# Selective scan: du x B kept in PSUM, a 512-wide scan, and the work ahead of it split by chunk

**Profiler page.** How to read it: one execution, slowest core, us unless ns; L and a number is a source line. 1 busy time by engine, 2 the same in 40 slices (tenths; PEclk the granted TensorE clock), 3 DMA queues, 4 the chain that set the end, 5 groups by cost and what they waited for, 6 DMA issues and landing times. The chain is left out here.

```text
span 1085.9 us, 14460 instructions; the slowest of 8 cores (1069.0 to 1085.9 us)
## 1 busy us (share of the span) xinstructions
PE 903.7 (83%) x4470; PEld 613.3 (56%) x4470; DVE 736.5 (68%) x1880; ACT 549.6 (51%) x1337; POOL 382.3 (35%) x482
## 2 busy tenths in 40 slices
PE   5999687878878778998888986665768998999888
PEld 3666465656656556666665851222325885666577
DVE  4777577777777746777647355999996415477642
ACT  2566477787777743666314126444430151577633
POOL 1445334344343431545112021677673114310020
PEclk9999699999999988999998877689888899589989
DMA  8100000000000000000000000000003000000000
GB/s 275 40 1 2 1 1 30 29 31 1 30 30 30 1 1 1 1 1 1 1 1 1 1 1 0 0 1 0 0 1 151 5 2 1 1 2 2 2 1 20
DMA packets 6556, 18.91 MB, mean 17 GB/s; under 512 B 336, under 2 KB 4688, under 8 KB 6352
## 3 DMA queue, kind: packets, MB, share of 16 engines
q1 hardware_dynamic: 6480, 17.98, 5.0%
HBM read 17.46 MB, written 0.52 MB: 17 GB/s over the span
## 5 line engine op out<-in xcount | busy, mean ns | idle before, releaser
L444 POOL TENSOR_TENSOR residual<-residual,arena 128x512 f32<-128x512 f32 x64 | 82.0, 1286 | 116.6 <-ACT arena L430 70.9
L1953 POOL TENSOR_TENSOR arena<-arena 128x512 f32<-128x512 f32 x64 | 102.4, 1621 | 43.6 <-ACT arena L1914 25.5
L2040 DVE TENSOR_TENSOR_SCAN arena<-arena 128x514 f32<-128x514 f32 x64 | 100.8, 1613 | 0.0
L857 POOL TENSOR_TENSOR arena<-arena 128x256 f32<-128x256 f32 x64 | 46.4, 725 | 121.7 <-ACT arena L820 58.2
L392 PEld LDWEIGHTS banks<-arena 128*128 128x128 f32 x512 | 66.4, 191 | 32.8 <-DVE arena L519 21.1
L1808 PE MATMUL banks<-arena,ident 128*128 128x512 f32 x128 | 81.3, 767 | 3.7 <-POOL arena L1953 3.7
L240 POOL TENSOR_SCALAR norm<-norm 128x4 f32<-128x4 f32 (+1 forms) x26 | 6.0, 231 | 211.5 <-DVE norm L220 211.4
L754 PE MATMUL banks<-arena 128*128 128x256 f32 x256 | 62.7, 388 | 17.3 <-ACT arena L814 17.3
L505 DVE TENSOR_SCALAR arena<-banks,w_l_ffn 128x512 f32<-128x512 f32 x64 | 48.0, 751 | 41.3 <-PE banks L383 41.3
L421 ACT ACTIVATE arena<-arena 128x512 f32<-128x512 f32 x64 | 40.3, 630 | 66.0 <-DVE arena L505 66.0
L430 ACT ACTIVATE arena<-banks,arena 128x128 f32<-128x128 f32 x256 | 71.9, 364 | 1.6 <-PE banks L392 1.6
(11 more groups left out here) (309 smaller groups left out, 2191.4 us busy)
## 6 DMA issues: line engine op xcount, KB each, us to landing
arena<-in_l_blocks SPq DMA_DIRECT2D x8, 774.5 KB, 4.6
arena<-in_l_experts SPq DMA_DIRECT2D x1, 4096.0 KB, 15.2
arena<-in_l_experts SPq DMA_DIRECT2D x1, 1920.0 KB, 15.1
w_l_attn<-in_l_attn SPq DMA_DIRECT2D x1, 770.0 KB, 16.6
w_l_ffn<-in_l_ffn SPq DMA_DIRECT2D x1, 769.0 KB, 16.0
arena<-in_l_experts SPq DMA_DIRECT2D x1, 768.0 KB, 9.1
w_l_attn<-in_l_attn SPq DMA_DIRECT2D x1, 712.0 KB, 14.2
residual<-in_x SPq DMA_DIRECT2D x1, 512.0 KB, 5.9
```

The source lines that it names most:

```text
L444: pool.tensor_tensor(self.x(n), self.x(n), self.y[self.buffer(e, n)], ALU.add).then_inc(self.done.sem, 1)
L1953: pool.tensor_tensor(by_seq(self.hc[k % 4]), self.tokens(self.h[k % 4]), by_seq(self.C[n % 2]), ALU.mult).then_inc(self.hc_ready.sem, 1)
L2040: dve.tensor_tensor_scan(self.h[k % 4], self.a[k % 8], self.bu[m], 0.0, ALU.mult, ALU.add).then_inc(self.h_ready.sem, 1)
```

**Old kernel.**

- median of 3 runs: 1101.76 us
- lowest and highest: 1087.68 and 1120.7 us
- the profiled execution's own time: 1087.68 us
- its span, slowest core (core 3): 1085.9 us
- spans of the 8 cores: 1069.0 to 1085.9 us
- busy: PE, DVE, ACT, POOL: 83%, 68%, 51%, 35%
- scan head, 638.0 to 674.5 us: DVE, ACT busy: 20.6, 19.5 us
- scan loop, 674.5 to 824.0 us: DVE, PE, POOL, ACT busy: 146.5, 97.7, 105.6, 59.0 us
- mean granted TensorE clock in head and loop: 0.77, 0.80

**Reference program.**

```python
xr = x @ w_in + b_in
xc, res = jnp.split(xr, 2, axis=-1)
u = jax.nn.silu(_causal_conv(xc, w_conv, b_conv))      # 4 taps
A = -jnp.exp(A_log)
dt, B, C = jnp.split(u @ w_x, [DTR, DTR + N], axis=-1) # 64, 16, 16
delta = jax.nn.softplus(dt @ w_dt)
deltaA = jnp.exp(delta[..., None] * A)
deltaBu = delta[..., None] * B[:, :, None, :] * u[..., None]
# over the tokens: h = deltaA * h + deltaBu
y = jnp.einsum('bldn,bln->bld', hs, C) + u * D
return y * jax.nn.silu(res) @ w_out
```

**Change tried.** VectorE writes du x B into two PSUM banks, 512 columns wide, and the scan reads it there. The decay's first column of each sequence is zero instead of a column between them; with no padding, h and the product with C are 512 wide too. The head's banks move to the Y banks to make room. The head goes by chunk of channels: separate signals for each chunk, dt projected before B and C, the convolution of the second round placed among the pieces, the softplus with ln(1 + e) formed on ScalarE by a bias of one, and the first round's du product on VectorE. The second round's subtractions run after states 0 and 2 of the first round.

```diff
-        self.a, self.bu, self.h = some(8, self.scanned), some(2, self.scanned), some(4, self.scanned)
-        self.hc, self.C = some(4), some(2)
+        self.a, self.h = some(8), some(4)
+        self.hc = some(4)
+        self.C = [self.cv[0][:, k * self.GROUP:(k + 1) * self.GROUP] for k in range(2)]
...
-    HEAD, B_BANK, C_BANK, Y = (0, 1), 2, 3, ((4, 5), (6, 7))
+
+
+    BU, B_BANK, C_BANK, Y = (0, 1), 2, 3, ((4, 5), (6, 7))
 
     XIN, RES = ((0, 1), (6, 7)), ((2, 3), (4, 5))
-    PARAMETERS = XIN
-
-
-
-    LEAD = (("parameters", 0), ("high", 0), ("rest0", 0), ("lower1", 0), ("rest1", 0), ("step", 0), ("lower2", 0),
-            ("exp", 0), ("spread", 0), ("parameters", 1), ("plus1", 0), ("log", 0), ("high", 1), ("delta", 0),
-            ("product", 0), ("rest0", 1), ("step", 1), ("decay0", 0), ("lower1", 1), ("decay1", 0), ("rest1", 1),
-            ("lower2", 1))
-    WHEN = {"exp": 2, "plus1": 3, "log": 3, "delta": 4, "product": 5}
-
-    def tokens(self, x):
-
-        return x.rearrange("p (s t) -> p s t", s=2)[:, :, 0:SEQ]
+    PARAMETERS, HEAD = XIN, Y
+
+
+
+    LEAD = (("conv0", 0), ("silu0", 0), ("conv1", 0), ("res", 0), ("silu1", 0), ("res", 1), ("low", 0), ("dt", 0),
+            ("parameters", 0), ("step", 0), ("conv0", 1), ("silu0", 1), ("high", 0), ("rest0", 0), ("lower1", 0),
+            ("conv1", 1), ("silu1", 1), ("table", 0), ("rest1", 0), ("lower2", 0), ("exp", 0), ("low", 1),
+            ("parameters", 1), ("dt", 1), ("high", 1), ("delta", 0), ("decay0", 0), ("product", 0), ("spread", 0))
+    WHEN = {"rest0": 0, "step": 0, "lower1": 1, "rest1": 2, "exp": 2, "lower2": 3, "delta": 4, "product": 5}
...
+            def low():
+                for m in range(M):
+                    pe.wait_ge(self.u_ready.sem, self.u_ready.at(r, m))
+                    i = pe.matmul(c.bank(self.PARAMETERS[r][0])[0:self.DTR, :], w["w_dt_in"][:, m * self.DTR:(m + 1) * self.DTR],
+                                  chunk(self.u[parity], m), start=m == 0, stop=m == M - 1)
+                i.then_inc(self.dt_psum.sem, 1)
+
             def parameters():
-                pe.wait_ge(self.u_ready.sem, self.u_ready.at(r))
-                pe.wait_ge(self.res_ready.sem, self.res_ready.at(r))
-                for bank, rows, name in ((0, self.DTR, "w_dt_in"), (1, self.ROWS, "w_bc")):
-                    for m in range(M):
-                        i = pe.matmul(c.bank(self.PARAMETERS[r][bank])[0:rows, :], w[name][:, m * rows:(m + 1) * rows],
-                                      self.u[parity][:, m * self.GROUP:(m + 1) * self.GROUP], start=m == 0, stop=m == M - 1)
-                i.then_inc(self.dt_psum.sem, 1)
+                for m in range(M):
+                    i = pe.matmul(c.bank(self.PARAMETERS[r][1])[0:self.ROWS, :], w["w_bc"][:, m * self.ROWS:(m + 1) * self.ROWS],
+                                  chunk(self.u[parity], m), start=m == 0, stop=m == M - 1)
+                i.then_inc(self.bc_psum.sem, 1)
 
             def step():
                 pe.wait_ge(self.dt_ready.sem, self.dt_ready.at(r))
 
-                pe.wait_ge(self.rest_ready[0].sem, self.rest_ready[0].at(r))
+                pe.wait_ge(self.res_ready.sem, self.res_ready.end(self.ROUNDS))
+                if r:
+                    pe.wait_ge(self.rest_ready[0].sem, self.rest_ready[0].at(r))
 
                 pe.wait_ge(self.main_ready.sem, self.main_ready.ago(r, 0, 1))
                 for m in range(M):
-                    i = pe.matmul(c.bank(self.HEAD[m]), w["w_dt"][:, m * P:(m + 1) * P], self.dt, start=True, stop=True)
+                    i = pe.matmul(c.bank(self.HEAD[r][m]), w["w_dt"][:, m * P:(m + 1) * P], self.dt, start=True, stop=True)
                 i.then_inc(self.z_psum.sem, 1)
 
-            return {"parameters": parameters, "step": step, "spread": lambda: spread(r, parity, 0)}
+            return {"low": low, "parameters": parameters, "step": step,
+                    "spread": lambda: spread(r, parity, 0)}
...
+            def silu(m):
+                act.wait_ge(self.conv.sem, self.conv.at(r, m * self.TW + self.TW - 1))
+                act.activation(chunk(self.u[r], m), chunk(self.cv[r], m), ACT.Silu).then_inc(self.u_ready.sem, 1)
+
+            def silu_res():
+                act.wait_ge(self.res_psum.sem, self.res_psum.at(r))
+                for m in range(M):
+                    i = act.activation(chunk(self.res[r], m), c.bank(self.RES[r][m]), ACT.Silu,
+                                       bias=w["b_in"][:, M + m:M + m + 1])
+                i.then_inc(self.res_ready.sem, 1)
+
+            def copy_dt():
                 act.wait_ge(self.dt_psum.sem, self.dt_psum.at(r))
                 act.wait_ge(self.z_psum.sem, self.z_psum.ago(r, 0, 1))
                 act.activation(self.dt, c.bank(self.PARAMETERS[r][0])[0:self.DTR, :], ACT.Copy).then_inc(self.dt_ready.sem, 1)
 
-                act.wait_ge(self.c_psum.sem, self.c_psum.ago(r, N - 1, 2 * N))
+            def table():
+                act.preload_act_table_set("natural_log_exp_and_others")
+
+            def high():
+                act.wait_ge(self.bc_psum.sem, self.bc_psum.at(r))
                 act.activation(self.parts[parity], c.bank(self.PARAMETERS[r][1])[0:self.ROWS, :], ACT.Copy).then_inc(
                     self.part_ready[0].sem, 1)
 
@@ -1881,30 +1899,31 @@
             def exp():
                 act.wait_ge(self.z_psum.sem, self.z_psum.at(r))
 
-                act.wait_ge(self.delta_ready.sem, self.delta_ready.ago(r, 0, 1))
+                act.wait_ge(self.delta_ready.sem, self.delta_ready.ago(r, 0, M))
                 for m in range(M):
-                    i = act.activation(chunk(self.e, m), c.bank(self.HEAD[m]), ACT.Abs)
-                i.then_inc(self.abs_ready.sem, 1)
-                act.wait_ge(self.abs_ready.sem, self.abs_ready.at(r))
-                act.activation(self.e, self.e, ACT.Exp, scale=-1.0).then_inc(self.exp_ready.sem, 1)
-
-            def log():
-
-                act.wait_ge(self.lost_ready.sem, self.lost_ready.at(r))
-                act.activation(self.log, self.u1, ACT.Ln).then_inc(self.log_ready.sem, 1)
-
-            return {"high": high, "lower1": lambda: lower(1), "lower2": lambda: lower(2), "exp": exp, "log": log,
-                    "decay0": lambda: decay(r, parity, 0), "decay1": lambda: decay(r, parity, 1)}
+                    act.activation(chunk(self.e, m), c.bank(self.HEAD[r][m]), ACT.Abs).then_inc(self.abs_ready.sem, 1)
+                for m in range(M):
+                    act.wait_ge(self.abs_ready.sem, self.abs_ready.at(r, m))
+                    act.activation(chunk(self.e, m), chunk(self.e, m), ACT.Exp, scale=-1.0).then_inc(self.exp_ready.sem, 1)
+                    act.wait_ge(self.exp_ready.sem, self.exp_ready.at(r, m))
+                    act.activation(chunk(self.log, m), chunk(self.e, m), ACT.Ln, bias=self.one).then_inc(
+                        self.log_ready.sem, 1)
+
+            pieces = {"silu0": lambda: silu(0), "silu1": lambda: silu(1), "res": silu_res, "dt": copy_dt, "high": high,
+                      "lower1": lambda: lower(1), "lower2": lambda: lower(2), "exp": exp}
+            if r == 0:
+                pieces.update({"table": table, "decay0": lambda: decay(r, parity, 0)})
+            return pieces
...
         def decay(r, parity, n):
-            if n == 0:
-                act.wait_ge(self.delta_ready.sem, self.delta_ready.at(r))
+            by_seq = lambda x: x.rearrange("p (s t) -> p s t", s=2)[:, :, 1:]
             for m in range(M):
                 k = M * n + m
+                if n == 0:
+                    act.wait_ge(self.delta_ready.sem, self.delta_ready.at(r, m))
 
                 act.wait_ge(self.h_ready.sem, self.h_ready.ago(r, k, 8))
-                act.activation(self.tokens(self.a[k % 8]),
-                               chunk(self.delta[parity], m).rearrange("p (s t) -> p s t", s=2), ACT.Exp,
+                act.activation(by_seq(self.a[k % 8]), by_seq(chunk(self.delta[parity], m)), ACT.Exp,
                                scale=self.A[:, m * N + n:m * N + n + 1]).then_inc(self.a_ready.sem, 1)
...
+            if n == 0 and r == 0:
+                decay(r, parity, 1)
...
-            pool.memset(xc.rearrange("p m s t -> p (m s t)"), 0.0)
-        for buffer in self.a + self.bu:
-            i = pool.memset(buffer.rearrange("p (s t) -> p s t", s=2)[:, :, SEQ:], 0.0)
+            pool.memset(xc[:, :, :, 0:self.TW - 1], 0.0)
+        pool.memset(self.one, 1.0)
+        for buffer in self.a:
+            i = pool.memset(buffer.rearrange("p (s t) -> p s t", s=2)[:, :, 0:1], 0.0)
         i.then_inc(self.pads_ready.sem, 1)
...
-                by_seq = lambda x: x.rearrange("p (s t) -> p s t", s=2)
-                pool.tensor_tensor(by_seq(self.hc[k % 4]), self.tokens(self.h[k % 4]), by_seq(self.C[n % 2]),
-                                   ALU.mult).then_inc(
```

(189 more changed lines are left out.)

**Estimate beforehand.** VectorE, never resting in the selective scan, was taken as the bound. Terms -26, -4, +1.5 and +3 sum to -25.5 us: 1062 from the profiled 1087.7 us, 1076 from the median; likeliest 1067 us, range 1050 to 1084.

**After the run.** Run time went down by 3.6%.

The changed kernel took 1070.89 us (median of 12 runs, 1051.16 to 1100.33); the kernel before took 1104.62 us in 12 runs. The ratio is 0.9641, with a 95% interval of 0.9567 to 0.9714, so it is faster by 32 to 48 us, about 40 by the middle. In some runs the cores of one die took longer at a lower granted clock, after the change in 7 of the 12, the profiled one among them; the ratio is taken over the others (1051.16 to 1066.12 us after), so it is lower than that of the two medians, 0.9695. The profiled run took 1070.3 us; its slowest core, core 1, has a span of 1068.5 us, the others 1040.4 to 1068.0 us.

The account below looks back on a forecast made before the run.

Parts of the forecast that it names:

- The scans fall to 1.165 us each, -26 us.: Scan loop: with du x B in PSUM, all 64 scans escape GpSimd contention and take 1.165 us, -26 us on VectorE's path.
- The head loses 4 us.: Ahead of the loop: dt projected first and work by chunk shorten the chain to the first product by some 4 us.
- The second round's subtractions cost 1.5 us in the loop.: Scan loop: the second round's two subtractions move in, each about the length of a product, +1.5 us.
- TensorE costs 3 us in the loop.: Scan loop: TensorE's state sums leave little room in a 3.45 us state when the clock is down, +3 us.
- The strongest way to the other side, a scan of 2.0 us from PSUM,: Scan loop: scans reading PSUM take say 2.0 us, products into PSUM slow too; 64 x 0.4 us more, about 1110 us.

**Why the prediction was right, and where its sum missed.**

The main cause of the measured time, 1104.62 us before and 1070.89 us after, is that VectorE's scans and GpSimd's multiplications no longer hold each other up: one of the scan's two operands, du x B, moved from SBUF to PSUM. With both operands in SBUF, the 64 scans took 100.8 us, a mean of 1.61 us; with du x B in PSUM 74.4 us, all of them between 1.18 and 1.22 us; the scan layer's loop went from 146.7 to 122.1 us. With du x B put back in SBUF and all else as changed, they took 103.0 us and the kernel 1103.45 us, where the kernel before took 1105.21 us beside it: no gain. With du x B in SBUF and GpSimd's multiplications cut to 64 of 512 columns, the scans took 1.23 us. The Trainium skill says the same ("SBUF — State Buffer", section "Who interferes with whom"): a VectorE instruction with two SBUF inputs contends with a GpSimd instruction that reads SBUF, and one with at most one SBUF input, outside the 2-port modes, does not. It calls this contention "an exclusive lock". The traces agree with both: a scan that began 0.08 us after a 1.27 us multiplication took 2.27 us, one that began first 1.20 us, and no scan with one operand in PSUM took over 1.22 us.

In the scan layer, the head reaches from the layer norm's first statistics to the first product du x B, the loop from there to the end of the last scan, and the tail to the next layer's first statistics. Times are medians of the 8 cores. Point by point:

- **The scans fall to 1.165 us each, -26 us.** Right: -26.4 us, and a pair of scans takes 2.32 us. The reason, contention with GpSimd over two SBUF operands, was read from the product du x B, which read one operand from PSUM and never grew beyond 0.68 us beside the same GpSimd work. With only this part on the kernel before, the loop fell from 146.7 to 119.5 us, VectorE's other instructions in it gaining a little too, and the kernel from 1105.21 to 1073.45 us (ratio 0.9721).
- **The head loses 4 us.** This step failed in size: 41.0 to 34.0 us, -7.0 us. It was argued mainly from dt being projected ahead of B and C, whose matmuls ran 5.28 us "before the dt copy could start". But in that trace they ended at 657.7 us, and ScalarE, which copies dt, was busy until 659.2 us: with the second round's gating Silus to 657.9 us, then with a table load. A wait that put B and C ahead again lengthened the head by only 0.8 us, no more than the same head differs by from run to run (medians of 33.5 to 34.7 us). With the order of the pieces alone undone the head took 36.4 us, so 2.4 us come from the order.

  The other 4.6 us come from the rest of the new head, which no run took apart; the traces with the old order show where they lie. The first convolution begins 9.35 us after the layer norm's first statistics and not 11.25 us: TensorE signals each chunk, and GpSimd, for whose zeroing of the padding ScalarE waits as well, is done with it after 7.79 us and not 9.67 us. The chain from the softplus's first instruction to the first product of the loop takes 8.1 us and not 10.7 us; of these 2.6 us, 2.1 us lie behind the softplus's last subtraction, where GpSimd's du product took 2.35 us before and VectorE's second one takes 0.69 us now. The prediction sized neither piece, didn't name the zeroing, and counted VectorE's taking over the du product as a brake.
- **The second round's subtractions cost 1.5 us in the loop.** Right: 0.66 + 0.92 = 1.58 us.
- **TensorE costs 3 us in the loop.** Too high: VectorE waited for it for 1.15 to 2.41 us. TensorE's granted clock in the loop was 0.90 or 0.91 on five cores and 0.74 to 0.88 on the three others (0.80 to 0.84 before), and the waits of 2.3 and 2.4 us fall on the two cores at 0.74 and 0.75. In the run with the old order, two cores at 0.76 and 0.77 waited 1.3 us. The clock may move this term, but not by much.
- **Not counted:** the tail, -1.2 us. After the last scan VectorE waited 2.34 us, on some cores 3.29 us, for GpSimd's last multiplication and TensorE's last sums before, and 1.57 to 1.78 us after. That a multiplication no longer stands still behind a scan fits this; it wasn't tested by itself.
- **The strongest way to the other side, a scan of 2.0 us from PSUM,** didn't come: 1.205 us in the mean, and the product grew by 8 ns in the median by writing PSUM. Its sum was loose, too: 64 x 0.4 = 25.6 us more is 1113 us from the profiled 1087.7 us and 1127 us from the median of 1101.76 us, not 1110 us.

The sum, -25.5 us, is thus some 7 us short of the 33 us measured in the layer: 3 us in the head, about 1.8 us at TensorE, 1.2 us in the tail, and 1.1 us in the softplus of the second round, which took 5.8 us of VectorE's time inside the loop where it took 6.9 us before. That the forecast of 1067 us lies only 4 us from the measured 1070.89 us is partly luck: it had been set between 1062 us, from the profiled 1087.7 us, and 1076 us, from the median of three runs. From the 1104.62 us that the kernel before took in 12 runs the same terms give 1079 us.

**What to carry to other kernels.**

When a VectorE instruction has a wide spread of durations in one form (1.19 to 3.30 us here) and another beside it has hardly any (0.65 to 0.68 us), compare where their operands lie before looking at the work itself. If GpSimd runs alongside, move one operand of the long instruction to PSUM; it may be the output of the engine's own previous instruction, and both engines gain (26.4 us of VectorE's time and 22.2 us of GpSimd's here). A chain that queues in order is shortened by finding the wait that comes last (here ScalarE's queue behind the second round's convolutions), not by starting an earlier link sooner. Small work that the chain waits for, such as zeroing a buffer, has to be shortened with it: before the change GpSimd's zeroing ended only 0.2 us before ScalarE began.

**What the runs showed of the hardware that was not expected.**

GpSimd's multiplication of 512 columns took 1.08 us at the least before, when it went as two runs of 256 out of a padded buffer, and 1.25 us at the least after (median 1.27 us), when it was one flat run of 512. It costs nothing after the change, as GpSimd has time to spare. But with du x B back in SBUF each state took 4.48 us in most of the loop, and in the trace before 4.31 us. The product of one state and that of the next start, with du x B back in SBUF:

```profile
735.81 1.26 DVE L2070 TENSOR_TENSOR arena<-arena,banks 128x512 f32<-128x512 f32 x2
...
740.29 1.25 DVE L2070 TENSOR_TENSOR arena<-arena,banks 128x512 f32<-128x512 f32 x2
```

And 32 x 0.17 = 5.4 us is the 5.5 us by which that loop is longer than before. So the longer multiplication, which a scan has to wait for in each state, can account for the difference: 1.25 - 1.08 = 0.17 us as well. It wasn't tested by itself, nor why the flat form is slower.

The hold-up goes both ways. Where the multiplication was cut to 64 columns and the scan read both operands from SBUF, it took 0.32 us in most of the cases with no scan beside it. Where it began beside a scan it took 1.09 us in the median and ended 0.11 us after the scan.
